# Moving operand splits and a side copy between VectorE, ScalarE and POOL in the expert stages of a GNN and MoE kernel

### What is the reference?

```python
x = x + _L0_gnn_ref(_layernorm(x), adj, ...)
x = x + _L0_ffn_ref(_layernorm(x)[None], ...)[0]     # E=16, H=1024, relu, top 2
x = x + _L1_gnn_ref(_layernorm(x), adj, ...)
x = x + _L1_ffn_ref(_layernorm(x)[None], ...)[0]     # E=8,  H=1024, gelu, top 2
# the expert layers, in essence
for e in range(E):
    h = act(xt @ W1[e] + b1[e])
    ye = h @ W2[e] + b2[e]
    out = out + ye * scores[:, e:e + 1]
```

### Which lines change?

In both expert stages:

- The copy of a tile's gates and token numbers (`side`) goes from VectorE to ScalarE, and in the first stage the copy of the gate column too.
- ScalarE casts one half of `w1hi` ahead of `hThi` and the other behind it; VectorE writes both halves of `w1lo` behind `hTlo`.
- The halves of `w2lo` go from POOL to VectorE, behind `hTlo` of the tile after the one that opens the expert.
- The scatters of even and odd tiles get a semaphore each. Before it starts, a scatter waits for the one two tiles back, and for the one directly before it only where a fourth row of the table says so (computed from where experts begin).
- Four small tiles share one buffer.

```diff
 def scatter(pair, odd):
     t = 2 * pair + odd
-    if not isinstance(t, int) or t > 0:
-        pool.wait_ge(S(f"y_out{l}"), 16 * t)
+    if not isinstance(pair, int) or pair > 0:
+        pool.wait_ge(S(f"y{odd}_out{l}"), 16 * pair)
     pool.wait_ge(S(f"side{l}"), t + 1)
     pool.tensor_copy(idx_use[:, odd:odd + 1], side[...]).then_inc(S(f"idx_s{l}"), 1)
     pool.wait_ge(S(f"idx_s{l}"), t + 1)
+    if not isinstance(t, int) or t > 2:
+        other = pool.value_load(table[0:1, 3, ds(t, 1)], min_val=0, max_val=1)
+        pool.wait_ge(S(f"y{1 - odd}_out{l}"), (pair - 1 + odd + other) * 16)
+    elif t > 0:
+        pool.wait_ge(S(f"y{1 - odd}_out{l}"), 16)
     pool.wait_ge(S(f"y_ready{l}"), t + 1)
...
-def split2_dyn(e, q):          # POOL
-    slot_w = ds((e + 1) % 2, 1)
-    pool.wait_ge(S("w2_hi"), W2_HI[l] + 2 * (e + 1) + q + 1)
-    step_apart(pool)
-    pool.tensor_tensor(w2lo[...], raw2[...], w2hi[...], ALU.subtract).then_inc(S("w2_split"), 1)
...
 # ScalarE
 def x_hi(t, odd):
     act.wait_ge(S(f"xt_done{l}"), t + 1)
     act.activation(xThi[:], ...)
+    act.activation(side[:, ds((t % XB) * SIDE, SIDE)], xg[odd][:, D:RW], ACT.Copy).then_inc(S(f"side{l}"), 1)
 def tile(...):
+    if l == 0:
+        if not isinstance(t, int) or t > 1:
+            act.wait_ge(S(f"y_ready{l}"), t - 1)
+        act.wait_ge(S(f"side{l}"), t + 1)
+        act.activation(gate_col[:, odd:odd + 1], side[...], ACT.Copy).then_inc(S("gate_col"), 1)
+        act.wait_ge(S("gate_col"), t + 1)
...
         with act.If(opens == 1):
-            for k in range(KD):
-                split1_dyn(e, k)
+            split1_dyn(e, 0)
     for b in range(HB):
         act.wait_ge(S(f"ht_done{l}"), HB * t + b + 1)
         act.activation(hThi[...], ...)
...
         with act.If(opens == 1):
+            split1_dyn(e, 1)
             act.wait_ge(S(f"y_done{l}"), t)
             for q in range(2):
                 split2_dyn(e, q)
...
 # VectorE
+def split2_dyn(e, q):
+    four = slice(4 * q, 4 * q + 4)
+    dve.wait_ge(S("w2_hi"), W2_HI[l] + 2 * (e + 1) + q + 1)
+    dve.tensor_tensor(w2lo[...], raw2[:, four, :], w2hi[...], ALU.subtract).then_inc(S("w2_split"), 1)
 def x_lo(t, odd):
     ...
-    dve.tensor_copy(side[:, ds((t % XB) * SIDE, SIDE)], xg[odd][:, D:RW]).then_inc(S(f"side{l}"), 1)
...
-    with dve.If(opens == 1):
-        for k in range(KD):
-            split1_dyn(e, k)
     add_b2(*tile_at(pair, odd, -1), e_before)
     for b in range(HB):
         dve.wait_ge(S(f"h_hi{l}"), HB * t + b + 1)
         dve.tensor_tensor(hTlo[...], ...)
+    with dve.If(opened == 1):
+        for q in range(2):
+            split2_dyn(e_before, q)
+    with dve.If(opens == 1):
+        for k in range(KD):
+            split1_dyn(e, k)
```

More of the change, by code:

```diff
@@ L88, in moe_gnn_kernel @@
         one = lasting("one", [P, 1], F32)
-        spare = lasting("spare", [P, 1], F32)
         nshift = lasting("nshift", [P, NT], F32)
@@ L119, in moe_gnn_kernel @@
         tcmp = lasting("tcmp", [P, 2, EMAX], F32)
-        tval = lasting("tval", [P, 3], F32)
-        tcol = lasting("tcol", [P, 5], F32)
-        table = lasting("table", [1, 3, TMAX], I32)
+        small = lasting("small", [P, 16], F32)[:]
+        tval, tcol, gate_col, spare = small[:, 0:4], small[:, 4:10], small[:, 10:12], small[:, 12:13]
+        table = lasting("table", [1, 4, TMAX], I32)
         last = lasting("last", [1, 2], I32)
@@ L125, in moe_gnn_kernel @@
         idx_use = lasting("idx_use", [P, 2], I32)
-        gate_col = lasting("gate_col", [P, 2], F32)
         shared = top[0]
@@ L562, in scatter, with tile @@
                     pool.indirect_dma_start(sum_d[l], bass.IndirectOffsetOnAxis(idx_use[:, odd:odd + 1], 0), y_sb[odd][:], None,
-                                            bounds_check=N + P - 1, oob_is_err=True, compute_op=ALU.add).then_inc(S(f"y_out{l}"), 16)
-                def split2_dyn(e, q):
-                    slot_w = ds((e + 1) % 2, 1)
-                    pool.wait_ge(S("w2_hi"), W2_HI[l] + 2 * (e + 1) + q + 1)
-                    step_apart(pool)
[L570 to L587, removed]
+                                            bounds_check=N + P - 1, oob_is_err=True, compute_op=ALU.add).then_inc(S(f"y{odd}_out{l}"), 16)
+                def tile(pair, odd):
                     scatter(*tile_at(pair, odd, -1))
                 pool.wait_ge(S(f"sum_in{l}"), 16 * (NT + 1))
-                tile(0, 1, second=True)
+                tile(0, 1)
                 pool.wait_ge(S("routed"), l + 1)
@@ L612, in expert_moves @@
                 pool.sem_inc(S("scattered"), 1)
-                pool.wait_ge(S(f"y_out{l}"), 16 * (2 * pair + 2))
+                for odd in range(2):
+                    pool.wait_ge(S(f"y{odd}_out{l}"), 16 * (pair + 1))
                 pool.sem_inc(S("y_all"), 1)
@@ L912, in tile @@
                         (e, opens), (e_before, _) = seen or (look(act, l, t), look(act, l, t - 1))
+                    if l == 0:
+                        if not isinstance(t, int) or t > 1:
+                            act.wait_ge(S(f"y_ready{l}"), t - 1)
+                        act.wait_ge(S(f"side{l}"), t + 1)
+                        act.activation(gate_col[:, odd:odd + 1], side[:, ds((t % XB) * SIDE + GATE - D + e, 1)], ACT.Copy).then_inc(S("gate_col"), 1)
+                        act.wait_ge(S("gate_col"), t + 1)
                     for b in range(HB):
@@ L920, in tile @@
                     if first:
-                        for k in range(KD):
-                            split1_dyn(0, k)
+                        split1_dyn(0, 0)
                     else:
                         with act.If(opens == 1):
-                            for k in range(KD):
-                                split1_dyn(e, k)
+                            split1_dyn(e, 0)
                     for b in range(HB):
@@ L935, in tile @@
                     if first:
+                        split1_dyn(0, 1)
                         for q in range(2):
@@ L1157, in counts @@
                 c.done(dve.tensor_tensor(tval[:, 1:2], pid[:, 0:1], tend[:, E - 1:E], ALU.is_lt))
+                dve.tensor_tensor(tcol[:, 5:6], tcol[:, 1:2], pid[:, 0:1], ALU.is_equal)
                 c.done(dve.tensor_scalar(tcol[:, 0:1], tcol[:, 0:1], float(E - 1), None, ALU.min))
+                dve.tensor_tensor(tval[:, 3:4], tval[:, 1:2], tcol[:, 5:6], ALU.is_equal)
                 dve.tensor_tensor(tcol[:, 2:3], tcol[:, 4:5], pid[:, 0:1], ALU.is_equal)
@@ L1168, in counts @@
                 dve.wait_ge(S("tabled"), l + 1)
-                dve.tensor_copy(table[:, :, 0:T], PS[0:1, bank, TABLE_AT:TABLE_AT + 3 * T].rearrange("p (a t) -> p a t", a=3)).then_inc(S("routed"), 1)
+                dve.tensor_copy(table[:, :, 0:T], PS[0:1, bank, TABLE_AT:TABLE_AT + 4 * T].rearrange("p (a t) -> p a t", a=4)).then_inc(S("routed"), 1)
             def first_w1lo(l, k):
@@ L1360, in split1_dyn @@
                                       ALU.subtract).then_inc(S("w1_split"), 1)
+                def split2_dyn(e, q):
+                    four = slice(4 * q, 4 * q + 4)
+                    dve.wait_ge(S("w2_hi"), W2_HI[l] + 2 * (e + 1) + q + 1)
+                    dve.tensor_tensor(w2lo[:, ds((e + 1) % 2, 1), four, :].rearrange("p a c d -> p (a c) d"), raw2[:, four, :],
+                                      w2hi[:, ds((e + 1) % 2, 1), four, :].rearrange("p a c d -> p (a c) d").bitcast(F32),
+                                      ALU.subtract).then_inc(S("w2_split"), 1)
                 def x_lo(t, odd):
@@ L1370, in add_b2 @@
                     dve.wait_ge(S(f"y_done{l}"), t + 1)
-                    if not isinstance(t, int) or t > 1:
-                        dve.wait_ge(S(f"y_out{l}"), 16 * (t - 1))
+                    if not isinstance(pair, int) or pair > 0:
+                        dve.wait_ge(S(f"y{odd}_out{l}"), 16 * pair)
                     b2 = b2_bc[:, ds(e % 4, 1), :].rearrange("p a d -> p (a d)")
                     if l == 0:
-                        dve.wait_ge(S("gate_col"), t + 1)
                         dve.scalar_tensor_tensor(y_sb[odd][:], b2, gate_col[:, odd:odd + 1], PS[:, Y_PS, 0:D],
@@ L1386, in tile @@
                     else:
[L1387 to L1392, removed]
+                        (e, opens), (e_before, opened) = seen or (look(dve, l, t), look(dve, l, t - 1))
                     for b in range(HB):
@@ L1401, in tile @@
                     seen = (look(dve, l, t + 1), (e, opens)) if ahead else None
[L1402 to L1405, removed]
-                        with dve.If(opens == 1):
-                            for k in range(KD):
-                                split1_dyn(e, k)
+                    if not first:
                         add_b2(*tile_at(pair, odd, -1), e_before)
@@ L1415, in tile @@
                                           ALU.subtract).then_inc(S(f"h_lo{l}"), 1)
+                    if first:
+                        for k in range(KD):
```

(14 more changed lines are left out.)

### Where does the old version spend its time?

The page is one execution under the profiler, slowest core; times in us unless marked ns, Lnnn a source line. Parts: engine busy times, 40 slices in busy tenths (PEclk is TensorE's granted clock), DMA queues, the critical chain, the costliest instruction groups (busy, mean ns, idle before and its releaser), DMA issues. The chain is left out here.

```text
span 1082.7 us, 23072 instructions
## 1 busy us (share of the span) xinstructions
PE 941.7 (87%) x6112; PEld 829.4 (77%) x6113; DVE 684.8 (63%) x1471; ACT 503.9 (47%) x834; POOL 392.7 (36%) x360
## 2 busy tenths in 40 slices
PE   7899999988599988998998467999669999999994
PEld 6557789988488777887887356899658888888884
DVE  7734556788377765768665466578737656656642
ACT  5233544543065645555554145554425544554531
POOL 3110002266235554546343422246615334424421
PEclk9899999999699999999999798999889999999997
DMA  9800011322856775656465390512456535335221
GB/s 367 356 1 1 20 40 40 109 81 86 278 143 190 213 224 162 194 137 209 128 178 179 88 397 1 214 58 86 133 167 188 144 85 138 94 85 143 36 37 25
DMA packets 82892, 147.66 MB, mean 136 GB/s; under 512 B 7696, under 2 KB 66448, under 8 KB 78736
## 3 DMA queue, kind: packets, MB, share of 16 engines
q1 hardware_dynamic: 57008, 115.42, 30.4%
q0 software_dynamic: 14016, 19.41, 9.6%
q10 hardware_dynamic: 11808, 12.10, 3.9%
HBM read 119.21 MB, written 27.69 MB: 136 GB/s over the span
## 5 line engine op out<-in xcount | busy, mean ns | idle before, releaser
L1759 PE MATMUL PS<-w2hi,hThi 128*128 (+1 forms) x608 | 179.2, 295 | 26.7 <-DVE hTlo L1412 25.3
L1761 PE MATMUL PS<-w2hi,hTlo 128*128 (+1 forms) x608 | 172.6, 284 | 0.0
L1760 PE MATMUL PS<-w2lo,hThi 128*128 (+1 forms) x608 | 172.5, 284 | 0.0
L1759 PEld LDWEIGHTS PS<-w2hi,hThi 128*128 128x128 f32 x608 | 116.8, 192 | 36.6 <-issue 36.3
L1544 PE MATMUL PS<-Xhi,Uhi 128*128 128x256 f32 x512 | 131.4, 294 | 14.5 <-ACT Uhi L673 7.7
L1049 DVE TENSOR_TENSOR Ulo<-AT,Uhi 128x1024 fp32r<-128x1024 f32 x86 | 104.9, 1227 | 55.7 <-ACT Uhi L673 55.0
L1732 PE MATMUL PS<-w1hi,xThi 128*128 (+1 forms) x312 | 131.8, 422 | 4.8 <-DVE xTlo L1364 2.6
L570 POOL TENSOR_TENSOR w2lo<-raw,w2hi 128x1024 f32 (+1 forms) x44 | 113.2, 2794 | 45.9 <-issue 42.0
L1545 PE MATMUL PS<-Xlo,Uhi 128*128 128x256 f32 x512 | 126.5, 285 | 0.0
L1734 PE MATMUL PS<-w1hi,xTlo 128*128 (+1 forms) x312 | 124.6, 399 | 0.0
L1733 PE MATMUL PS<-w1lo,xThi 128*128 (+1 forms) x312 | 124.2, 398 | 0.0
(11 more groups left out here) (201 smaller groups left out, 1877.2 us busy)
## 6 DMA issues: line engine op xcount, KB each, us to landing
raw<-in_L_ffn_W_dram SPq DMA_DIRECT2D x48, 1024.0 KB, 5.9
AT<-in_adj_dram SPq DMA_DIRECT2D x32, 1024.0 KB, 14.6
b_bc<-in_L_ffn_b_dram SPq DMA_DIRECT2D x24, 512.0 KB, 4.6
xg<-xs_d ACTq DMA_DIRECT2D x82, 144.0 KB, 2.1
R<-in_x_dram SPq DMA_DIRECT2D x8, 512.0 KB, 4.6
xs_d<-dummy SPq DMA_DIRECT2D x26, 144.0 KB, 2.8
b_bc<-in_L_ffn_b_dram SPq DMA_DIRECT2D x24, 128.0 KB, 6.0
out_dram<-R SPq DMA_DIRECT2D x16, 128.0 KB, 1.7
```

What stands on the lines that cost most here:

```text
L1759: pe.matmul(yp, hThi[:, k, :], hi, start=(k == 0), stop=False)
L1760: pe.matmul(yp, hThi[:, k, :], lo, start=False, stop=False)
L1761: ins = pe.matmul(yp, hTlo[:, k, :], hi, start=False, stop=(k == HC - 1))
```

### How long did it take before?

| what | value |
|---|---|
| time, median of 3 runs | 1084.58 us (1084.34 to 1089.05) |
| the profiled execution's own time | 1085.54 us |
| its span in the profile | 1082.7 us |
| busy, share of the span | PE 87%, PEld 77%, DVE 63%, ACT 47%, POOL 36% |
| first expert stage, 290 to 600 us | PE busy 282.45, DVE 211.06, ACT 166.63, POOL 141.19 us |
| second expert stage, 800 to 1082 us | PE busy 253.27, DVE 163.39, ACT 138.14, POOL 99.09 us |
| granted TensorE clock in the two stages | 0.98, 0.97 |

### Did it help?

The edit cost 0.85% of the run time.

The change makes the kernel slower: 1095.17 us (median, 1094.24 to 1095.75) against 1084.46 us (median of four runs, one more than the table of before has), a ratio of 1.0085 (95% interval 1.006 to 1.011). I had forecast 1067 us.

A forecast was written before the change was run, and what follows sets the result against it. The prediction took TensorE to set the pace in both expert stages: from 1084.6 us, 22 us of hTlo waits recovered and 5 us of hrow waits added gave about 1067 us, range 1055 to 1080.

The forecast's parts named there:

- TensorE's wait for hTlo: Both expert stages, first down matmul: its 25.3 us in 31 waits for VectorE would go at the 22 openings.
- 22 of these 25 us would be kept: Expert stages: of TensorE's 25.3 us of waits for hTlo, 22 us counted as recovered.
- the sum: Whole kernel: 1084.6 - 22 + 5 = about 1067 us.
- w2lo on VectorE would be paid by the side copy: First stage, VectorE: 30 added w2lo halves cost 37 us, departing side copies 43.8 us, so it is no fuller.
- I had raised the wait for hrow by 5 us: TensorE, twice per expert: 2.4 us of w2lo ahead of hrow bias raises its wait from 4.8 to about 10 us.
- the later load of raw2: Expert stages: later w2lo delays the next load of raw2, hurting most at experts of two tiles; no separate size.
- The case that I gave for "slower": Displaced halves delay hrow, or late raw2 delays ScalarE, 1.5 us at 22 openings: 33 lost, 22 gained, about 1094 us; chance 0.06.
- The side copy: VectorE: 170 ns undisturbed, 1123 ns on average beside POOL's w2lo, thought to cause the other waits; it leaves VectorE.
- overlapping scatters: Scatters of neighbouring tiles: off the path, worth under 1 us.

### Why was the prediction wrong?

The main cause of the slowdown is the move of w2lo, the low part of the next expert's W2, from POOL to VectorE and one tile later. With w2lo alone put back on POOL the kernel took 1074.06 us, 21 us less than the changed kernel's 1095.17 and 1.06% less than the kernel before (0.9856 to 0.9932). All other parts of the change together are worth some 11 us.

Point by point:

- **That TensorE's wait for hTlo would go: right.** 25.3 us of waits before, none in the list after. The time from the first transpose of x to the first down matmul, which holds this wait, shrank by 16.8 us in the first stage and 14.1 us in the second.
- **That 22 of these 25 us would be kept: wrong.** This was the first step of the sum to fail. A wait that is removed is kept only if no other chain ends just behind it. Here one did: hrow bias, activation, xThi, xTlo. After hTlo was freed, the next up product waited for xTlo (9.7 us in 24 waits of at most 0.9 us, before 2.6 us in 4) and once 4.2 us for w1lo. The time from the first transpose of h to the first up matmul, which holds these waits, grew by 13.8 + 7.3 = 21.1 us; with w2lo alone back on POOL it still grew by 9.7 + 5.4 = 15.1 us. With w1hi and w1lo alone put back ahead of hThi and hTlo, the kernel took 1093.0 us, not to be told from 1095.2: the waits for hTlo came back and those behind the transposes of h shrank.
- **That w2lo on VectorE would be paid by the side copy: wrong in kind.** VectorE did get no fuller (684.8 us busy before, 670.1 after). But 22 pairs of halves, 2.35 us in a row ahead of the next hrow bias, are not exchanged for side copies that were long only beside POOL's work. I had raised the wait for hrow by 5 us for it. The listed waits for hrow rose by 7.7 us, of which 4.8 at one place, the late load below. Where a second buffer for W2 took away all effect of the late load, these waits were 4.8 us, no more than before, and the kernel still took 1089.1 us against 1074.1 with w2lo on POOL: about 15 us for the engine and the place, for which the sum had no term.
- **That the later load of raw2, the buffer for W2, hurts most at two-tile experts: named, not priced, and at the wrong expert.** I never looked for an expert of one tile. There the load was issued at 408.1 us instead of 398.0; ScalarE stood 9.5 us instead of 6.0 waiting for it, ahead of the activation; TensorE waited 8.0 us instead of 3.2 for hrow; and in the window from 405 to 425 us the granted clock was 0.74 instead of 0.91. The four tiles around it took 47.4 us instead of 37.5: as much as nearly the whole 10.7 us by which the kernel got slower, the other gains and losses nearly cancelling. With the second buffer they took 36.5, yet the kernel gained only 6 us. Holding w2lo back on POOL in the same way took the kernel from 1074.1 to 1110.3 us, and seven openings waited for W2.
- **The case that I gave for "slower": right in naming the two parts, w2lo on VectorE and the late raw2, but its number fits by luck.** It had 1.5 us lost at each of 22 openings and 22 us gained, "about 1094 us" (1084.6 + 33 - 22 is 1095.6), and the kernel took 1095.17. But ScalarE was held up long at one opening, not at 22, and most of what was gained was taken back by the chain of xTlo. I had given this case 0.06.
- **The side copy: right that it is better off VectorE's chain,** but not because it stays long there. With the side and gate copies alone put back on VectorE, w2lo staying there too, each side copy took 170 to 174 ns, and the kernel took 1102.4 us (its interval overlaps the changed kernel's). The long ones, up to 3687 ns, need POOL's w2lo beside them. The Trainium skill, "SBUF — State Buffer", section "SBUF: two separate sides", says that VectorE and GpSimd share one pair of ports under an exclusive lock, held for a whole instruction. The trace agrees that one waits for the other: side copies of up to 3687 ns beside POOL halves of 2.8 us, and 174 ns at most without them. But the longest copy is longer than the longest POOL half (2974 ns), so there the wait was for more than one instruction.
- **That overlapping scatters are worth under 1 us: not tried by itself.** They are in the kernel of 1074.06 us too, so they don't cause the slowdown.

What stays open is how the 15 us between two buffers for W2 with w2lo on VectorE (1089.1) and w2lo on POOL (1074.1) divide. In the first stage they lie 5.2 us behind the transposes of h, 4.4 behind down, 3.2 behind up and 1.8 behind the transposes of x. Most of the 4.4 us is the clock: the down matmuls of one tile take 2.96 us, and those of three tiles near the end of the stage took 4.5, 5.3 and 4.5 us with two buffers, all at the lower level of the clock, against 3.0, 4.5 and 3.0 us with w2lo on POOL, where the middle ones alone ran at the lower level. Moving w2lo on VectorE to ahead of hTlo made the kernel 10 us slower, so it showed that this place is worse, not what the other one costs. At the end of the first stage run guarded pairs, two tiles each that are skipped if they don't exist. Six tiles there take 52.5 us instead of 45.7, still 50.0 us with w2lo on POOL and 53.8 with two buffers, which is one reason why the second buffer gained so little; the cause of the waits at the ends of these pairs wasn't tried.

### What carries over to other kernels?

Before a removed wait is booked as gain, find the chain that ends next behind it on the same engine; here it ended within a microsecond and took back 21 of 31 us. When work that frees a buffer moves later, follow the buffer to its next load and its first reader, and price it at the shortest group in the data (here an expert of one tile), not at the mean one. Here work that started early in a free engine's idle time was worth more than the same work done in half the time, later, on an engine that carries the chain.

### What did the runs show of the hardware?

A VectorE copy of 128x32 fp32 within SBUF takes 170 ns, and up to 3687 ns beside a POOL tensor_tensor of 128x1024. POOL's half has a median of 2929 ns in the kernel before, and of 2398 ns in the kernel that has w2lo on POOL but the side copies on ScalarE. The two lines (min, median, max ns), before and then that one:

```profile
L570 POOL TENSOR_TENSOR w2lo<-raw,w2hi x44: 2344/2929/2974, 302.6 to 1016.0; 128x1024 f32 x40, 128x1024 fp32r<-128x1024 f32 x4
```

```profile
L573 POOL TENSOR_TENSOR w2lo<-raw,w2hi x44: 2351/2398/3302, 303.8 to 1007.4; 128x1024 f32 x40, 128x1024 fp32r<-128x1024 f32 x4
```

Other VectorE work changed as well between these two kernels, so the side copy is only the likeliest reason.

w1lo on VectorE, a tensor_tensor that reads two SBUF operands, stayed at 1214 to 1226 ns in that kernel, where POOL's longest halves (3302 ns) start while a w1lo is under way. With w2lo on POOL but held back, one w1lo half, at 409 us, started while POOL's half ran, and took 3108 ns:

```profile
L1372 DVE TENSOR_TENSOR w1lo<-raw,w1hi x44: 1211/1218/3108, 301.4 to 1037.4; 128x1024 f32 x40, 128x1024 fp32r<-128x1024 f32 x4
```

The reverse shows in the changed kernel, where w2lo is on VectorE. POOL's index cast of 128x1, whose median was 184 ns before, starts there in the middle of the two halves and ends as they end (355.30 and 355.28 us):

```profile
352.93 2.35 DVE L1356 TENSOR_TENSOR w2lo<-raw,w2hi 128x1024 f32 x2
...
353.65 1.65 POOL L556 CAST idx_use<-side 128x1 int32 x1
```

The halves change over at 354.1 us, so the cast waited through the rest of the first and all of the second. TensorE did not wait for these casts.
